# A Mamba-style block with attention on 8 cores: gate rows made in the front, sixth convolution chunk on TensorE, last stages without barriers between them

## The diff under test

The gate moves to the front. After the convolution TensorE projects the normalised image to the gate channels in 12 units (8 of 128 rows with one matmul, 4 of two chunks' 64 rows with two), ScalarE applies silu among its silus of the convolution, and 12 groups of DMA store the rows; the gate and output stage loads them. It no longer transposes the input again, projects it or applies the silu. Chunk 3 of the convolution goes from VectorE to TensorE. TensorE gets matmuls whose result nobody reads (`keep_busy`) ahead of the first drives and around the rendezvous behind the scan. The rendezvous behind the gate and output stage goes; the Gram matrix is summed inside that stage, five of the eight token transposes come before the folding, banks are dealt anew, and the feed-forward of the next pair is started ahead of the second half of a pair. The output product now writes to tiles of its own (`gv`) instead of over `yv`.

```diff
-PE_CHUNKS = (4, 5, 6, 7, 2)
+PE_CHUNKS = (4, 5, 6, 7, 2, 3)
-DVE_CHUNK = 3
...
+EARLY_TURNS = 5
+TURN_BANKS = (7, 7, 7, 7, 7, 6, 7, 6)
+ATTEND_BANKS = (4, 5, 0, 1, 4, 5, 2, 3)
+UP_BANKS = (4, 5, 0, 1)
+Z_UNITS = [(kind, 2 * m + e) for m in range(NCH // 2) for kind, e in (("lo", 0), ("lo", 1), ("hi", 0))]
+Z_BANKS = (0, 1, 4, 5)
+Z_SLOTS = 7
+Z_BEFORE = {4: 5, 7: 4}
...
                 def pre(ch, nx):
                     store_c(ch)
+                    for i in range(len(Z_UNITS) - Z_SLOTS, len(Z_UNITS)):
+                        wait_apart(sp, z_stored[i % Z_SLOTS], z_done(i))
                     store_delta(ch)
...
+            for i, (kind, r) in enumerate(Z_UNITS):
+                slot = i % Z_SLOTS
+                sp.wait_ge(z_silu, i + 1)
+                if kind == "lo":
+                    sp.dma_start(z_dram[0:DLO, r * T:(r + 1) * T], z_st[slot]).then_inc(z_stored[slot], 16)
+                else:
+                    for e in range(2):
+                        sp.dma_start(z_dram[DLO:DI, (r + e) * T:(r + e + 1) * T], z_st[slot][e * DHI:(e + 1) * DHI, :]).then_inc(z_stored[slot], 16)
             rendezvous(sp, 0)
...
+            def silu_z(i):
+                slot = i % Z_SLOTS
+                if i >= Z_SLOTS:
+                    act.wait_ge(z_stored[slot], z_done(i - Z_SLOTS))
+                act.wait_ge(z_made, i + 1)
+                act.activation(z_st[slot], bank(Z_BANKS[i % len(Z_BANKS)]), ACT.Silu).then_inc(z_silu, 1)
...
+            for i, ((kind, c), products) in enumerate(zip(PLACED, PRODUCTS_BEFORE)):
                 for _ in range(products):
                     multiply(n)
                     n += 1
+                for _ in range(Z_BEFORE.get(i, 0)):
+                    silu_z(unit)
+                    unit += 1
                 silu_lo(c) if kind == "lo" else silu_hi(c)
             assert n == len(PRODUCTS)
+            for i in range(unit, len(Z_UNITS)):
+                silu_z(i)
...
+            def gate_rows(i):
+                kind, r = Z_UNITS[i]
+                to = bank(Z_BANKS[i % len(Z_BANKS)])
+                if i >= len(Z_BANKS):
+                    pe.wait_ge(z_silu, i - len(Z_BANKS) + 1)
+                elif Z_BANKS[i] in PE_CHUNKS:
+                    pe.wait_ge(lo_silu, LO_ORDER.index(Z_BANKS[i]) + 1)
+                for e in range(1 if kind == "lo" else 2):
+                    rows = xT_img[:, 1 + (r + e) * ROWS:1 + (r + e + 1) * ROWS, 1:W + 1]
+                    part, weights = (slice(0, P), w_z[:, 0:DLO]) if kind == "lo" else (slice(e * DHI, (e + 1) * DHI), w_z[:, DLO:DI])
+                    mm = pe.matmul(to[part, :].rearrange("p (r w) -> p r w", w=W), weights, rows, start=True, stop=True)
+                mm.then_inc(z_made, 1)
...
+                def keep_busy(to, rounds):
+                    for _ in range(rounds):
+                        for j in range(NJ):
+                            pe.matmul(bank(to)[j * CW:(j + 1) * CW, :], ident[:, j * CW:(j + 1) * CW], xw_lo[:, 0:2, :].rearrange("p k d -> p (k d)"), start=True, stop=True)
...
                     for v in range(2):
                         turn_du(ch, v)
+                    keep_busy(Y_BANK, 6)
                     fill(ch, 0)
...
+                bypass_lo(0)
+                bypass_lo(1)
+                keep_busy(4, 2)
+                rendezvous(pe, 1)
+                keep_busy(4, 2)
+                mean_bypass(0)
+                turn_bypass(0)
                 for r in range(NCH):
+                    project_out(r)
                     if r + 1 < NCH:
-                        mean(r + 1)
+                        mean_bypass(r + 1)
                     if r + 2 < NCH:
-                        turn_x(r + 2)
+                        bypass_lo(r + 2)
                     turn_out(r)
                     if r + 1 < NCH:
-                        project_bypass(r + 1)
-                    if r + 2 < NCH:
-                        project_z(r + 2)
-                    if r + 1 < NCH:
-                        project_out(r + 1)
-                rendezvous(pe, 2)
+                        turn_bypass(r + 1)
+                    if r >= 3:
+                        gram(r - 3)
+                    if r >= NCH - 2:
+                        turn_tokens(r - NCH + 2)
+                gram(NCH - 3)
+                turn_tokens(2)
+                gram(NCH - 2)
+                turn_tokens(3)
+                turn_tokens(4)
+                gram(NCH - 1)
...
+                for c in range(0, NCH, 2):
+                    if c + 2 < NCH:
+                        turn_normed(c + 2)
+                        turn_normed(c + 3)
+                        up(c + 2)
+                        up(c + 3)
+                    down(c)
+                    down(c + 1)
...
-            for t in range(9):
-                tap(dve, acc_lo[:, DVE_CHUNK, :], in_lo, DVE_CHUNK * ROWS, 0, t, dve_tap, t)
-                if t in (2, 4, 6):
-                    place(PLACED[1 + t // 2])
-            for item in PLACED[5:]:
+            for item in PLACED[2:]:
                 place(item)
```

More of the change, by code:

```diff
@@ L170, in build, with z_dmas, z_done @@
         product = cvw(NSLOT * T).rearrange("p (i t) -> p i t", t=T)
+        z_st = [arena[:, NG * T + i * T:NG * T + (i + 1) * T] for i in range(4)] + [cvw(T) for _ in range(Z_SLOTS - 4)]
         assert cvw.at <= XT_AT, cvw.at
+        z_dram = nc.dram_tensor("z_rows", (DI, L), F32, kind="Internal").ap()
+        def z_dmas(i):
+            return 1 if Z_UNITS[i][0] == "lo" else 2
+        def z_done(i):
+            return 16 * sum(z_dmas(m) for m in range(i % Z_SLOTS, i + 1, Z_SLOTS))
         class Within(Carve):
@@ L215, in build @@
         shared = cv.at
-        dup_d, dup_a, dup_h = ([cv(DUPW) for _ in range(2)] for _ in range(3))
+        dup_a = [cv(DUPW)]
+        cv.at = AFTER_DRIVES
+        dup_d = [cv(DUPW) for _ in range(2)]
+        dup_a.append(cv(DUPW))
+        dup_h = [cv(DUPW) for _ in range(2)]
         y_sh = [cv(T, DHI) for _ in range(2)]
[L218 to L221, removed]
+        yv, sqv, gv = ([[cv(T), cv(T, DHI)] for _ in range(2)] for _ in range(3))
         o_w = [cv(T, D + 1) for _ in range(2)]
@@ L224, in build @@
         var_t, rs_t = cv(TT), cv(TT)
+        x_turned = [cv(T, D + 1) for _ in range(EARLY_TURNS)]
+        assert cv.at <= ARENA - 4 * T
+        cv.at = ARENA - 4 * T
+        zv = [[cv(T), cv(T)] for _ in range(2)]
         cv = Carve()
@@ L231, in build @@
         m_sb = cv(D, D + 1)
-        xaT = [cv(T, D + 1) for _ in range(2)]
+        xaT = [x_turned[n] if n < EARLY_TURNS else cv(T, D + 1) for n in range(NCH)]
         qx = [cv(T // 4, D).bitcast(F8) for _ in range(2)]
@@ L463, in image, with load_z @@
                 load(late_loads, late_loaded)
+                def load_z(r):
+                    p, rows = r % 2, z_dram[DLO:DI, r * T:(r + 1) * T]
+                    sp.dma_start(zv[p][0], z_dram[0:DLO, r * T:(r + 1) * T]).then_inc(z_loaded[p], 16)
+                    for h in range(2):
+                        sp.dma_start(zv[p][1][h * DHI:(h + 1) * DHI, :], rows).then_inc(z_loaded[p], 16)
+                load_z(0)
+                load_z(1)
                 load_x(x_again)
@@ L467, in image @@
                 rendezvous(sp, 1)
-                rendezvous(sp, 2)
+                for r in range(2, NCH):
+                    wait_apart(sp, d_g, 2 * r - 2)
+                    wait_apart(sp, d_pb, r - 1)
+                    load_z(r)
                 for m in range(NCH // 2):
@@ L726, in shift @@
                                    rotated(dup_h[p], slice(DHI, P), 2 * W + 1, r * ROWS), ACT.Copy).then_inc(d_shift, 1)
[L728 to L737, removed]
                 def squares(r):
                     n, p = r, r % 2
+                    if r >= 2:
+                        act.wait_ge(d_pw, n - 1)
                     for z in range(2):
@@ L780, in image @@
                         save_bypass(r + 1)
-                    if r + 2 < NCH:
[L782 to L785, removed]
+                    if r >= NCH - 2:
+                        save_turned(r - NCH + 2)
                 square_centered(NCH - 1)
-                rendezvous(act, 2)
+                for n in range(2, EARLY_TURNS):
+                    save_turned(n)
                 def save_gram():
@@ L819, in image @@
                 save_gram()
-                save_turned(0)
                 save_keyed()
+                save_turned(5)
                 save_folded()
[L823 to L833, removed]
@@ L834, in image @@
-                rendezvous(act, 3)
+                save_turned(6)
+                square_centered(NCH)
+                save_turned(7)
+                square_centered(NCH + 1)
+                quantize(0)
+                quantize(1)
+                save_up(0)
+                square_centered(NCH + 2)
+                save_up(1)
+                quantize(2)
+                quantize(3)
+                square_centered(NCH + 3)
```

(80 more changed lines are left out.)

387 lines of the change are left out of this document (198 added, 189 removed).

## The program it belongs to

```python
def _ss2d(x, ...):                       # x is the group-normalised image
    xz = x @ in_proj_w.T
    xh, z = jnp.split(xz, 2, axis=-1)    # 192 convolved channels, 192 gate channels
    xc = silu(depthwise_conv3x3(xh) + conv_b)
    xs = [diagonal order, antidiagonal order, both reversed]     # K = 4
    dts, Bs, Cs = split(einsum(xs, x_proj_weight))
    delta = softplus(einsum(dts, dt_projs_weight) + bias)
    hst = hst * exp(delta * A) + (delta * u) * B      # 4096 steps, 192 x 16 states, 4 directions
    y = einsum(hst, C) + D * xs
    y = y01[:, 0][..., inv_d] + y01[:, 1][..., inv_a] # back to image order
    yn = (y - mean) * rsqrt(var + 1e-5) * ln_w + ln_b
    return yn * silu(z) @ out_proj_w.T

x = x + _ss2d(_gn(x), ...)
t = t + linear_attention(_ln_t(t))       # six heads, no softmax
t = t + ffn(_ln_t(t))                    # 96 -> 384 -> 96, operands rounded to fp8e5
```

## Baseline

| | before |
|---|---|
| median of three runs | 1289.63 us |
| the profiled execution | 1292.68 us, span 1290.8 us |
| TensorE (matmul) busy | 1112.0 us, 86% |
| VectorE busy | 1082.7 us, 84% |
| GpSimd busy | 992.0 us, 77% |
| ScalarE busy | 852.5 us, 66% |

### Its profile

How to read it: one execution, slowest core, us unless ns; L and a number is a source line. 1 busy time by engine, 2 the same in 40 slices (tenths; PEclk the granted TensorE clock), 3 DMA queues, 4 the chain that set the end, 5 groups by cost and what they waited for, 6 DMA issues and landing times.

```text
span 1290.8 us, 62625 instructions; the slowest of 8 cores (1278.8 to 1290.8 us)
## 1 busy us (share of the span) xinstructions
PE 1112.0 (86%) x27532; PEld 593.4 (46%) x27532; DVE 1082.7 (84%) x1123; ACT 852.5 (66%) x1325; POOL 992.0 (77%) x580
## 2 busy tenths in 40 slices
PE   6925988988989999989898989999999876899676
PEld 3413545544545455555544545545555443222463
DVE  4782889999989999999999989999999898366366
ACT  3464667777777767766767767776777652577134
POOL 3722889989999999999988889889999987035321
PEclk8967899999999999999999999999999998699855
DMA  5004655555555555555555555655555553000001
GB/s 153 1 0 115 156 133 134 133 132 140 142 144 148 146 142 145 144 136 144 149 132 132 132 140 146 151 154 141 136 139 147 132 132 89 0 1 1 1 1 50
DMA packets 146442, 145.00 MB, mean 112 GB/s; under 512 B 72207, under 2 KB 106640, under 8 KB 146172
## 3 DMA queue, kind: packets, MB, share of 16 engines
q1 hardware_dynamic: 146172, 141.00, 42.3%
HBM read 122.57 MB, written 18.35 MB: 109 GB/s over the span
## 4 chain that ended last, share of the span: by engine, by line
PE 49%; issue 17%; DVE 12%; POOL 12%; ACT 6%; SPq 2%; DMA 0%; POOLq 0%; DVEq 0%; ACTq 0%
PE ps L957 23%; PE ps L967 12%; DVE arena L1255 8%; POOL arena L283 7%; PE ps L924 4%; PE ps L925 3%; ACT arena L695 2%; POOL arena L537 2%; PE ps L939 1%; PE ps L1129 1%; DVE arena L269 1%; POOL arena L571 1%; DVE u_hi L1239 1%; POOL arena L503 1%; PE ps L883 1%
## 5 line engine op out<-in xcount | busy, mean ns | idle before, releaser
L1255 DVE TENSOR_TENSOR_SCAN arena<-arena,ps 128x512 f32<-128x512 f32 x768 | 908.6, 1252 | 88.6 <-PE ps L957 85.4
L283 POOL TENSOR_TENSOR arena<-arena 128x1024 f32<-128x1024 f32 x384 | 758.4, 1993 | 84.1 <-DVE arena L1255 81.0
L957 PE MATMUL ps<-arena 64*32 64x128 f32 x24576 | 489.1, 281 | 95.7 <-issue 62.5
L695 ACT ACTIVATE arena<-arena,expA 128x512 f32<-128x512 f32 x768 | 485.0, 713 | 112.3 <-PE ps L967 103.8
L957 PEld LDWEIGHTS ps<-arena 64*32 64x32 f32 x24576 | 368.7, 106 | 350.9 <-issue 347.9
L967 PE MATMUL ps<-arena,gather 128*32 128x512 f32 x1536 | 265.2, 606 | 7.0 <-POOL arena L283 5.4
L924 PE MATMUL ps<-u_lo,xw_lo 128*128 128x512 f32 x128 | 74.4, 663 | 26.5 <-DVEq L150 25.4
L967 PEld LDWEIGHTS ps<-arena,gather 128*32 128x32 f32 x1536 | 45.3, 108 | 88.0 <-issue 75.2
L659 ACT ACTIVATE arena<-ps 128x256 f32<-128x256 f32 x64 | 31.1, 488 | 77.6 <-PE ps L939 77.6
L503 POOL TENSOR_TENSOR arena<-arena,u_hi 128x512 f32<-128x512 f32 x32 | 41.1, 1285 | 36.6 <-ACT arena L635 36.6
L925 PE MATMUL ps<-u_hi,xw_hi 128*128 128x512 f32 x128 | 66.3, 599 | 0.0
(11 more groups left out here) (157 smaller groups left out, 900.7 us busy)
## 6 DMA issues: line engine op xcount, KB each, us to landing
arena<-delta_rows SPq DMA_DIRECT2D x384, 128.0 KB, 3.2
arena<-b_runs SPq DMA_DIRECT2D x256, 128.0 KB
arena<-c_rows SPq DMA_DIRECT2D x256, 128.0 KB, 3.0
delta_rows<-arena SPq DMA_DIRECT2D x32, 256.0 KB, 2.7
delta_rows<-arena SPq DMA_DIRECT2D x32, 128.0 KB, 3.8
b_runs<-arena SPq DMA_DIRECT2D x256, 4.0 KB, 1.9
b_runs<-arena SPq DMA_DIRECT2D x4, 512.0 KB, 5.9
arena<-in_x SPq DMA_DIRECT2D x4, 384.0 KB, 6.9
```

The lines of the kernel that those rows point to most:

```text
L283: return eng.tensor_tensor(ch.weighed(s)[:, :, flip], ch.span(s)[:, :, flip], c_row[:, :, flip], ALU.mult)
L695: act.activation(ch.span(s, a), delta_rep[:, g, :], ACT.Exp, scale=expA[:, ch.k, i:i + 1]).then_inc(decay_ready, 1)
L957: mm = pe.matmul(to, du_t[ch.par][rows, k, g * CW:(g + 1) * CW], spots[rows, j, :, :], start=True, stop=True)
L1255: dve.tensor_tensor_scan(ch.span(s, a)[:, flip], ch.span(s, a)[:, flip], driven[:, :, a][:, flip], before, ALU.mult, ALU.add).then_inc(sca ...
```

## Forecast, written ahead of the run

The prediction left the scan almost alone, took TensorE as full in the gate and output chunks and no engine as full in the feed-forward. Sum: +6 -1 -11 -8 -8 -7 = -29 us, 1260 us, range 1245 to 1274.

## Measured

New time over old: 0.9733, so faster.

The kernel went from 1290.01 us (median of four runs, 1279.69 to 1312.68) to 1251.36 us (median of four runs, 1246.48 to 1257.01): ratio 0.9733, 95% interval 0.9695 to 0.9771, faster by 2.7%. The forecast was 1260 us in a range of 1245 to 1274. Some executions are slow ones (as the one of 1312.68 us), and ratios and means over several executions leave them out, so the ratio is not that of the medians.

The account below looks back on a forecast made before the run.

Parts of the forecast that it names:

- front: Before the scan: sixth convolution chunk ends TensorE at 81 us instead of 73, delaying gate silus; about 6 us longer.
- warm start: Before the scan's first drives: keeping TensorE warm gives back 1 us.
- start of the stage behind the scan: Rendezvous to first inverse deviation: 17 us instead of 28, without transposes, gate projection and silu, doubles done early; -11 us.
- the chunks of that stage: Gate and output stage, TensorE full: gate passes out, Gram piece in, 11 us a chunk becomes about 9.8; -8 us.
- attention and feed-forward: Feed-forward, no engine full: overlapping pairs and earlier transposes save some 7 us, until VectorE binds.
- The Gram block: Behind the eight chunks: the 8.46 us block and the barrier before it shrink to the last piece; -8 us.
- The rival that would have made it slower: Gate-row stores delay scan start 10 us, chunk period becomes a 13 us semaphore chain: 1294 us; slower by over 2%: 0.03.

## Looking back

### Why the forecast held, and where its terms were off

**The main cause.** The time fell because the stages behind the scan were packed closer, above all the one in which TensorE was full. On the mean of the eight cores, from the scan's last addition to the end the kernel took 192.0 us before (29.8 + 77.4 + 20.2 + 64.6) and 146.0 after (23.1 + 59.0 + 12.3 + 51.6): 46 us, of which the longer front gave 8.2 back. The net 37.8 us agree with the fall of the medians, 1290.01 to 1251.36 us (ratio 0.9733, 0.9695 to 0.9771). The largest piece is the gate and output stage, 77.4 to 59.0 us from the inverse deviation of its first chunk to that of its last. There TensorE was full (20.00 us of a 20 us window), and the change took the gate's projection and transposes off it, 2.6 us a chunk. With just that work put back as products that nobody reads, on TensorE alone, the stage took 69.1 us and TensorE was full again (40.00 of 40 us): 10.1 of the 18.4 us are this work.

**The sum.** The forecast was 29 us less, the stages gave 37.8. Its terms missed by +2.2 us (front), +1 (warm start), +4.3 (start of the stage behind the scan) on one side and by -10.4 (the chunks of that stage) and -6.0 (attention and feed-forward) on the other. That the total stayed in the range of 1245 to 1274 us owes something to misses that cancel.

**The front, forecast +6 us, measured +8.2: right in mechanism.** The step was that the sixth convolution chunk makes TensorE end at 81 us instead of 73, so the gate silus put ahead of chunk 0's silu cannot begin before 82. They began at 82.93 us after 5.89 us of idle ScalarE. With chunk 3 back on VectorE the front ended at 101.6 instead of 107.1 us: 5.5 us are the price of moving that chunk, and the 2.8 us that stay go with the gate's twelve silus, their products and stores. VectorE's nine taps, done again in that run, did not hold the front up.

**Start of the stage behind the scan, forecast -11 us, measured -6.7: over-counted.** The step was "I count 17 us" from the rendezvous to the first inverse deviation; from the scan's last addition, about 1 us earlier, it was 23.1. The count did not see that GpSimd now multiplies the second chunk by its gate (3.29 us) before it takes the first deviation, and before the change took the deviation first. So part of this miss is work that left the next stage: both together were forecast 19 us shorter and are 25.1 us shorter. Beside that, six cores took about 22 us and two 26, the two whose clock fell to 0.50 for 10 us after the rendezvous. The kernel before ran 20 to 25 us of this stretch at 0.50 on all eight cores; how much of the 6.7 us is the clock, and how much the removed work, no run divides. The unread products put there to hold the clock do so in part (without them every core had 7 to 21 us at 0.50), but they gain little time: without any of them the stretch took 24.4 us, and the kernel 1255.03 us, not distinguishable from 1251.36.

**The chunks of that stage, forecast 9.8 us a chunk and -8 us, measured 8.4 and -18.4: the term that was mis-sized.** That TensorE bound it was right. What left it was under-counted. The sum had 1.7 us of gate passes a chunk out and 0.65 us of Gram passes in. Read from start to start in the timelines of one core, between the two marks: six gate projections of 2.1 us and five times four transposes of 0.48 us left (15.0 us; the transposes were named in the forecast for the stretch ahead, and are not in this term); the second halves of the mean and bypass products, now on different rows of TensorE, start within 0.01 us of each other, which turns 2.08 us into 1.05 six times (6.2 us); three bypass products now fall ahead of the first mark (2.9 us); 38 Gram passes came in (3.7 us). This makes some 20 us less, and TensorE's busy time between the marks fell from 73.7 to 53.5 us. The stage fell by a little less, 76.6 to 58.9 us on that core, since TensorE is no longer alone on the path. The saving by different rows was hardly needed: with both halves on the same rows TensorE was busy 4.5 us longer and the stage took 60.2 us, only 1.2 more. On two of the eight cores before the change the clock was at 0.50 for 8 us of the stage, which there took 80.0 us; this makes the mean 77.4.

**The Gram block, forecast -8 us, measured -7.9: right.** Of its 8.46 us, 1.40 us are left in front of the folding, since the sum grows inside the stage before it, where there is room.

**Attention and feed-forward, forecast -7 us, measured -13.0: half seen.** The step was that no engine is full, so that overlapping pairs and earlier transposes would together gain 7 us until VectorE binds. With the feed-forward serial again and all else kept, the part took 58.3 us instead of 51.6: overlap alone gave 6.7 us. VectorE does 42.8 us of work either way, in 50 us or in 57. The remaining 6.3 us lie ahead of the end of the first pair (first finished tokens 27.5 us after the folded matrix with the serial order, 34.8 before the change). They come with the new order of the attention part and with a higher granted clock (0.70 against 0.55 over the last part on one core); which piece of it was not tried.

**The scan, forecast -1 us for the warm start: nothing.** The kernel before with the warm start alone has a ratio of 0.9984 (0.9944 to 1.0023). The two profiled executions differ by 12 us in the scan, though its instructions are the same; with the warm start alone the scan of the kernel before took 987.1 us instead of 995.3, against 982.9 after. Whoever subtracts one execution from the other there credits the change with at least 8 us that it did not make; the mean spans of 18 and of 4 executions, 1276.4 and 1238.4 us, leave nothing for the scan.

**The rival that would have made it slower** (stores of the gate rows hold up the scan, and the new order turns into a chain of 13 us a chunk) did not occur: from first projection to first scan step it was 21.9 us against 22.5, and a chunk took 8.4 us.

### What to carry to other kernels

Price an engine that is full by the distance from start to start in the timeline, not by counting passes, list everything that leaves or enters between two marks, and check that the marks stand at the same work on both sides. Write down how much the engine will still wait afterwards: here TensorE worked 53.5 of 58.9 us after the change, so 4.5 us more of work cost 1.3 us there, and 12.6 us more cost 10.1. Before work is moved to an engine that is idle on average, ask what waits behind it in that engine's order; the sixth convolution chunk took 7.7 us of idle TensorE and cost 5.5 us because the gate products stood behind it. Compare stages on all cores, and give a stage without an edit its own scatter before a difference in it is believed.

### What the runs showed of the hardware

Two fp32 products with 64 rows each, one on rows 0 to 63 and one on rows 64 to 127, into different banks, start together (1142.26 us, both), and the next product starts 1.05 us later, against 1.9 us when both stand on rows 0 to 63 (1136.53 to 1138.44). By the Trainium skill's page "TensorE: Matmul & The Clock Gate", section "Part 3: Packing small matmuls — row/col tiling", small matmuls on distinct row groups run concurrently; the trace agrees.

After the rendezvous behind the scan the granted clock stayed at 1.00 on some cores and fell to 0.50 for 10 us on others of the same execution of the same program (1116 to 1126 us on core 3, none on core 6): 26.3 against 21.9 us for the same stretch. With the unread products two cores of eight were at 0.50 for 10 us there; without them four were for 17 to 21 us and four for 6.8 us, and those last four were no slower (21.8 to 22.0 us). In the kernel before all eight were at 0.50 for 20 to 25 us.
